# Second attention: the normed rows written by ScalarE, and each preparation step one head later

**Profile.** How to read it: one execution, slowest core, us unless ns; L and a number is a source line. 1 busy time by engine, 2 the same in 40 slices (tenths; PEclk the granted TensorE clock), 3 DMA queues, 4 the chain that set the end, 5 groups by cost and what they waited for, 6 DMA issues and landing times. The chain is left out here.

```text
span 3527.6 us, 74551 instructions
## 1 busy us (share of the span) xinstructions
PE 2931.7 (83%) x23326; PEld 2287.8 (65%) x23328; DVE 2543.1 (72%) x7077; ACT 2031.2 (58%) x4997; POOL 1296.7 (37%) x1568
## 2 busy tenths in 40 slices
PE   5999999999999955999963887787777778548998
PEld 3777777777777733799952665565565666447777
DVE  4999999999999869433336887787777878643444
ACT  3777777777777730455543766676666666413443
POOL 0000000000000021677754666666666767415430
PEclk9999999999999987999976988898889989858999
DMA  3000000000000030111131000000000000201111
GB/s 91 31 28 30 30 27 30 30 28 30 28 30 30 31 102 13 36 48 47 46 88 46 1 2 3 2 2 2 2 2 2 2 2 2 63 40 39 38 39 30
DMA packets 97823, 103.73 MB, mean 29 GB/s; under 512 B 22800, under 2 KB 73104, under 8 KB 96928
## 3 DMA queue, kind: packets, MB, share of 16 engines
q1 hardware_dynamic: 84720, 74.08, 6.8%
q0 software_dynamic: 12832, 26.31, 2.5%
HBM read 78.32 MB, written 22.02 MB: 28 GB/s over the span
## 5 line engine op out<-in xcount | busy, mean ns | idle before, releaser
L567 ACT ACTIVATE PN<-duo,nmax 128x512 f32<-128x512 f32 (+3 forms) x1024 | 526.1, 526 | 298.5 <-DVE nmax L451 295.4
L1620 DVE TENSOR_SCALAR PT<-duo 128x384 int32<-128x384 int32 (+1 forms) x768 | 413.5, 593 | 217.7 <-PE duo L1810 209.9
L451 DVE CUSTOM_DVE_ANT_0 duo<-duo,maskW 128x512 f32<-128x512 f32 (+3 forms) x1024 | 475.0, 514 | 21.6 <-PE duo L633 21.5
L1697 ACT ACTIVATE PT<-PT 128x384 f32<-128x384 f32 (+1 forms) x768 | 373.6, 554 | 186.9 <-DVE PT L1620 186.0
L244 POOL TENSOR_TENSOR rstd<-mv,half 128x4 f32<-128x4 f32 x32 | 32.4, 1014 | 1071.2 <-DVE mv L228 1071.1
L632 PE MATMUL duo<-KH,QS 128*128 128x256 f32 (+2 forms) x1024 | 386.5, 388 | 6.7 <-DVE QS L440 3.3
L647 PE MATMUL duo<-ident,PN 128*128 128x128 f32 x2560 | 348.8, 275 | 1.3 <-DVE PT L474 1.3
L647 PEld LDWEIGHTS duo<-ident,PN 128*128 128x128 f32 x2560 | 288.8, 141 | 68.3 <-issue 45.9
L474 DVE COPY PT<-duo 128x512 f32<-128x512 f32 x384 | 261.8, 682 | 79.9 <-PE duo L647 78.8
L633 PE MATMUL duo<-KL,QS 128*128 128x256 f32 (+2 forms) x1024 | 316.8, 326 | 0.0
L1518 POOL TENSOR_TENSOR PT<-PT,Dg 128x256 f32<-128x256 f32 x256 | 196.0, 766 | 327.7 <-ACT PT L1697 326.8
(11 more groups left out here) (371 smaller groups left out, 7348.0 us busy)
## 6 DMA issues: line engine op xcount, KB each, us to landing
RS<-recd SPq DMA_DIRECT2D x256, 128.0 KB, 2.8
rows<-hn_h SPq DMA_DIRECT2D x32, 256.0 KB, 2.3
yg<-ffn SPq DMA_DIRECT2D x32, 256.0 KB, 3.5
W<-in_w SPq DMA_DIRECT2D x3, 1792.0 KB, 12.4
X<-in_x SPq DMA_DIRECT2D x16, 256.0 KB, 5.4
Y<-in_w SPq DMA_DIRECT2D x2, 2048.0 KB, 9.8
out<-X SPq DMA_DIRECT2D x16, 256.0 KB, 2.3
hg<-rows,idx POOLq DMA_INDIRECT x136, 2.5
```

The lines of the kernel that those rows point to most:

```text
L451: ins = nc.vector.tensor_tensor_reduce(out=tile, in0=tile, in1=maskW[:, (NT - 1 - i) * P:S], scale=-1.0, scalar=-MASKED, op0=ALU.add, op1= ...
L567: ins = act.activation(PN[:, h % 4, pc:pc + (i + 1) * P], bank[(3 * h + k) % SRING][:, c:c + (i + 1) * P], ACT.Exp, bias=nmax[:, h % 2, i: ...
L1620: nc.vector.tensor_scalar(PT[:, h % PRING, c:c + w].bitcast(I32), bank[(3 * h + k) % SRING][:, m:m + w].bitcast(I32), 0x7FFFFFFF, None, AL ...
L1697: act.activation(pt, pt, ACT.Square, bias=POW_EPS * QUARTER, scale=QUARTER).then_inc(s_p, 1)
```

**Old kernel.**

| what | value |
|---|---|
| time, median of 3 executions | 3538.35 us (3527.62 to 3543.2) |
| profiled execution, its own time | 3529.32 us |
| profiled execution, span | 3527.6 us |
| TensorE busy | 2931.7 us, 83% of the span |
| VectorE busy | 2543.1 us, 72% |
| ScalarE busy | 2031.2 us, 58% |
| GpSimd busy | 1296.7 us, 37% |
| mean granted TensorE clock | 0.918 |
| first to last scores of the second attention | 1925.8 to 3013.4 us |

**Task.**

```python
h = _layernorm(x, axis=-1) * (1 + ca) + sa
qkvgr = jnp.einsum('btc,oc->bto', h, W)
log_g = log_sigmoid(qkvgr[..., 3 * C:])            # one gate per head and row
log_G = cumsum(log_g, axis=1)
S = jnp.einsum('bhtd,bhsd->bhts', Q, K)
Z = 2 * log(abs(S) + 1e-07) + log(scale) + log_G[t] - log_G[s]   # causal
P = exp(Z - rowmax)
y = (P @ V) / P.sum(-1)
x = x + ga * y
```

**Change tried.** ScalarE writes the normed rows `xn` in head 2 as four activations with a scale and a bias per row; VectorE computes only the bias, `-mean * rstd`. The slots `XT`, `Z`, `K0`, `Q0` and `VT` move from 2, 3, 4, 8, 12 to 3, 4, 5, 9, 13, and three later steps of the gate keep or come nearer to their old heads. The waits that guard the shared banks follow the new order of the slots.

```diff
@@ -1404,15 +1404,16 @@
             Uo = sb(mem, "Uo", [P, HG1, NT - 1, VW])
             ytmp = sb(mem, "ytmp", [P, NT, D])
             rec = sb(mem, "rec1", [P, H1, NT])
+            shift = sb(mem, "shift1", [P, NT])
             DECAY, OWN, EARLY = bank[3:6]
             MISC = (bank[7], bank[6])
-            XT, Z, K0, Q0, VT, END = 2, 3, 4, 8, 12, 15
+            XT, Z, K0, Q0, VT, END = 3, 4, 5, 9, 13, 15
             (s_in, s_cst, s_nch, s_gch, s_och, s_fch, s_pch, s_var, s_rstd, s_norm, s_xt, s_h, s_z, s_ab, s_mn, s_ez, s_lz, s_g, s_et, s_eg,
              s_en, s_enc, s_kp, s_kh, s_k, s_qp, s_qh, s_q, s_v, s_vc, s_vd, s_qs, s_st, s_mag, s_p, s_dg, s_de, s_pd, s_pv, s_oc,
-             s_ot, s_u, s_y, s_x) = (sem(f"a1_{n}") for n in (
+             s_ot, s_u, s_y, s_x, s_sh) = (sem(f"a1_{n}") for n in (
                  "in", "cst", "nch", "gch", "och", "fch", "pch", "var", "rstd", "norm", "xt", "h", "z", "ab", "mn", "ez", "lz", "g", "et",
                  "eg", "en", "enc", "kp", "kh", "k", "qp", "qh", "q", "v", "vc", "vd", "qs", "st", "mag", "p", "dg", "de", "pd", "pv",
-                 "oc", "ot", "u", "y", "x"))
+                 "oc", "ot", "u", "y", "x", "sh"))
             QUARTER = HD1 ** -0.25
             GLINKS = 7
 
@@ -1534,8 +1535,10 @@
                             ch = Chain(dve, s_nch, NORM_LINKS, b)
                             norm_stats(dve, b, 0, ch, s_var)
                             ch.end()
-                        if slot == XT - 1:
-                            norm_rows(dve, b, s_rstd, s_norm, b + 1)
+                        if slot == 1:
+                            dve.wait_ge(s_rstd, b + 1)
+                            nc.vector.scalar_tensor_tensor(out=shift[:, :], in0=mv[:, :, 0], scalar=-1.0, in1=rstd[:, :],
+                                                           op0=ALU.mult, op1=ALU.mult).then_inc(s_sh, 1)
 
                         if slot == Z:
                             dve.wait_ge(s_ab, b + 1)
@@ -1558,15 +1561,15 @@
                         if slot == Z + 3:
                             link(nc.vector.tensor_tensor_scan(g[:, :], keep[:, :], lz[:, :], 0.0, ALU.mult, ALU.add), 2)
 
-                        if slot == Z + 5:
+                        if slot == Z + 4:
                             if not fresh:
                                 dve.wait_ge(s_dg, (b - 1) * H1)
                             link(nc.vector.tensor_copy(gp[par][:, :], g[:, :]), 3)
-                        if slot == Z + 7:
+                        if slot == Z + 6:
                             link(nc.vector.tensor_tensor(gr[:, :], g[:, :], gp[par][:, :], ALU.subtract), 4)
                             nc.vector.tensor_copy(gp[par][32:64, :], gr[32:64, :])
                             link(nc.vector.tensor_copy(gp[par][64:P, :], gr[64:P, :]), 5)
-                        if slot == Z + 9:
+                        if slot == Z + 7:
                             link(nc.vector.tensor_tensor(gr[64:P, :], gr[64:P, :], gp[par][64:P, :], ALU.subtract), 6)
                             link(nc.vector.tensor_copy(gp[par][64:P, :], gr[64:P, :]), 7)
                             nc.vector.tensor_scalar(gn[par][:, :], gp[par][:, :], -1.0, None, ALU.mult).then_inc(s_g, 1)
@@ -1640,8 +1643,14 @@
                 @block.scalar
                 def _(act):
                     def pre(act, b, par, slot, fresh):
+                        if slot == 2:
+                            act.wait_ge(s_sh, b + 1)
+                            for i in range(NT):
+                                last = act.activation(xn[:, i, :], X[:, bass.ds(b * NT + i, 1), :].rearrange("p o d -> p (o d)"),
+                                                      ACT.Identity, bias=shift[:, i:i + 1], scale=rstd[:, i:i + 1])
+                            last.then_inc(s_norm, 1)
                         if slot == XT:
-                            norm_scalar(act, hT[:, :], s_xt, s_h, b + 1)
+                            norm_scalar(act, hT[:, :], s_xt, s_h, b + 1, MISC[XT % 2])
                         if slot == Z:
                             act.wait_ge(s_z, b + 1)
                             act.activation(lz[:, :], MISC[Z % 2], ACT.Abs).then_inc(s_ab, 1)
@@ -1714,14 +1723,14 @@
                         if slot == XT:
                             pe.wait_ge(s_norm, b + 1)
                             if not (fresh and isinstance(b, int) and b == 0):
-                                pe.wait_ge(s_vc, b)
+                                pe.wait_ge(s_enc, b)
                             for i in range(NT):
                                 last = nc.tensor.transpose(MISC[XT % 2][:, i * P:(i + 1) * P], xn[:, i, :], ident[:, :])
                             last.then_inc(s_xt, 1)
                         if slot == Z:
                             pe.wait_ge(s_h, b + 1)
                             if not (fresh and isinstance(b, int) and b == 0):
-                                pe.wait_ge(s_enc, b)
+                                pe.wait_ge(s_q, b * NG1)
                             nc.tensor.matmul(MISC[Z % 2], Wr[:, :], hT[:, :], start=True, stop=True).then_inc(s_z, 1)
                         if K0 <= slot < K0 + NG1:
                             n = slot - K0
@@ -1747,7 +1756,7 @@
                             last.then_inc(s_v, 1)
                         if slot == END:
                             pe.wait_ge(s_eg, 2 * b + 2)
-                            pe.wait_ge(s_q, (b + 1) * NG1)
+                            pe.wait_ge(s_vc, b + 1)
 
                     def decays(slot):
                         if slot == END:
```

**Predicted.** No engine is full; in the second attention a head ends with whichever wait ends last. 4.4 - 2.9 - 0.9 = 0.6 us, times 15 preparations about 9 us, a little more for TensorE's clock: 3525 us, range 3495 to 3550.

**Outcome.** New time over old: 1.0053, so slower.

| | kernel before | with the change |
|---|---|---|
| median | 3533.97 us (3526.79 to 3545.24, 8 runs) | 3553.25 us (3546.07 to 3560.84, 8 runs) |
| ratio, 95% interval | | 1.0053 [1.0036, 1.007] |
| profiled execution, its own time | 3529.32 us | 3560.84 us |
| first to last pass of the second attention, profiled | 1086.8 us | 1119.1 us |

The change makes the kernel about 19 us slower. The engines' busy times are nearly those of before (VectorE 2547.0 us, GpSimd 1291.6).

What follows compares the result with a forecast made beforehand.

Steps and rivals of the forecast that it cites:

- a sum of 9 us gained: Second attention: net gain 0.6 us a batch, times 15 hidden preparations, about 9 us.
- a little more: Extra gain, given no size, if TensorE, no longer stalled at head 2, keeps its clock.
- VectorE is busy with outputs and the division for 5.86 us: Head 5, order before the change: this VectorE work keeps the 4.5 us from key copy to exponential's end hidden.
- Removing the stall in head 2 gains 4.4 us a batch: Heads 2 to 3: next pass 3.0 us after head 2's, where it took 7.4; gain about 4.4 us a batch.
- ScalarE's two table loads, moved from head 5 to head 6, cost 2.9 us a batch: Head 6 has only 2.3 us of VectorE work beside the logarithm's loads, so VectorE idles about 2.9 us.
- Small reorderings of subtractions cost 0.9 us a batch: Second attention, from the shift by one head: reordered subtractions cost perhaps 0.9 us.
- The forecast's way to a loss: Table loads expose 5 us, not 2.9: loss 1.5 us a batch, about 3560 us; slower by over 0.5%: chance 0.17.

**Why the prediction was wrong.**

The forecast was 3525 us (3495 to 3550), from a sum of 9 us gained and a little more; measured were 3553.25 us against 3533.97, a loss of 19 us.

**The main cause.** The change removes a stall in head 2 and so pushes heads 2 to 4 together. GpSimd, which used to catch up in that stall, then works without a pause into head 5. VectorE's sum of the heads' outputs, with both operands in SBUF, waits there for the end of GpSimd's run: 3.9 us and not 0.7 in every batch of the loop. TensorE needs the sum before it may overwrite the accumulator and idles 3.5 us where it idled 0.6. Behind that wait its granted clock falls to 0.50 (1.2 GHz of 2.4) in 13 of the 14 batches of the loop, where the kernel before had 1.00. In this kernel the slow clock adds 1 us a batch at most: heads 5 to 9 took 15.2 us a batch before the change, 19.5 in the one batch whose clock stayed at 1.00, where ScalarE's table loads show instead, and 19.5 to 20.5 in the others.

Two runs show the cause from two sides. With GpSimd's six products of values and decay moved from head 2 to head 0, so that it is less behind, the changed kernel took 3514.08 us (ratio to the kernel before 0.9956), while the same move in the kernel before changed nothing (3534.34 us, ratio 1.0005). With the sum reading one operand from PSUM, so that it need not wait, the changed kernel took 3499.19 us (ratio 0.99), and heads 5 to 7 fell from 172.8 to 137.9 us in all (136.0 before the change). Part of that second gain lies in heads 9 to 11 and has nothing to do with the change.

The Trainium skill states the contention in "SBUF — State Buffer", section "Who interferes with whom": a VectorE instruction with two SBUF inputs contends with a GpSimd instruction that reads SBUF. The traces agree: 3.9 us with two inputs from SBUF, 0.27 us with one.

Point by point:

- *The step that failed* is the line "VectorE is busy with outputs and the division for 5.86 us" in head 5, taken over unchanged for the new order, with no term for a wait of VectorE on GpSimd. That stretch became 8.0 us, because its sum depends on how far GpSimd is behind, and the forecast never followed GpSimd. With TensorE's wait behind it, heads 5 to 7 cost 36.8 us in the profiled executions; with GpSimd's products moved early they gave 21.4 us instead, and the time fell into the forecast's range.
- *Removing the stall in head 2 gains 4.4 us a batch.* Right in size: 70.0 us in 15 batches between the passes of heads 2 and 3, that is 4.67 a batch. Part of it is TensorE's clock, which the forecast put on top as "a little more": in the three batches before the change in which the clock stayed at 1.00, this stretch took 6.1 us and not up to 7.66. Between heads 3 and 4 another 1.1 us a batch came.
- *ScalarE's two table loads, moved from head 5 to head 6, cost 2.9 us a batch.* Missed. In the changed kernel they cost nothing that can be measured: with the logarithm that brings them put back beside head 5 it took 3554.04 us. TensorE was still busy, late and slow, when ScalarE came out of the loads. The mechanism is real but lay in the shadow of a longer stall: once GpSimd's products were moved, TensorE waited 2 us for ScalarE behind the loads and heads 7 to 9 grew by 20.4 us (1.4 a batch). And it could not then be had back: with the products moved and the logarithm put back as well, the time was 3515.83 us.
- *Small reorderings of subtractions cost 0.9 us a batch.* Probably too low. Heads 12 to 14 lost 8.1 us (0.5 a batch); of the gate's three later steps on VectorE two kept their heads, and the last went one head earlier than before (slot 12 to 11). Heads 7 to 9 still take 27.9 us (1.9 a batch) more than before the change in the run with the products moved and the logarithm put back, where neither the loads nor GpSimd's run into head 5 weigh on these heads. A scan of VectorE that lasts 1.2 us or more moved there from head 7 to head 8; its share was not isolated.
- *Heads 9 to 11* cost another 22.0 us, for which the forecast had no term. VectorE's cast of the gate, just ahead of the next sum, takes 0.9 us and not 0.5, TensorE's wait for that sum grew from 1.9 to 2.3 us or more, and the clock fell in 13 of 15 batches and not in 3. With GpSimd's products moved early half of this loss remains (11.0 us).
- *The forecast's way to a loss* was that the loads expose 5 us. The loss came, by another way.
- *Which part did it.* Moving the slots alone, with the normed rows left on VectorE, gave 3547.39 us: it makes 80.3 of the 86.6 us gained in heads 2 to 4, and most of the loss. The rows on ScalarE add 6.3 us to the gain in heads 2 to 4; their effect on the whole time is not resolved (ratios 1.0041 [1.0027, 1.0054] and 1.0053 [1.0036, 1.007]).

What stays open: the loss in heads 4 to 5 (12.8 us), what the moved scan costs in heads 7 to 9, and why the cast ahead of head 10 became longer. How much the sum from PSUM would give in the kernel before was not tried.

**What to carry to other kernels.**

When a change shortens a stall, ask which other engine used it to catch up, and follow that engine's work forward to the next place where it shares something with the engine on the path. An operation whose end releases another engine should not depend on that: here it was enough to let it read one operand from PSUM, and the wait moved to a division that TensorE does not wait for. A cost that is hidden behind a longer wait is worth nothing until that wait is gone (the table loads: nothing, then 1.4 us a batch), so price costs in the order in which they end and not one by one.

**What the runs showed of the hardware.**

VectorE's sum of two SBUF operands, 0.27 us alone, waited in two ways for a GpSimd that works back to back: to the end of the instruction in progress (0.53 or 0.72 us), or through several instructions to the end of the whole run, 0.13 us behind it (3.9 us, four more instructions; 4.82 us in the last batch of the changed kernel). Offset alone does not decide: in the last batch, where the program is the same, the sum began 0.10 us into the same GpSimd instruction in two kernels and took 4.82 us in one and 0.76 us in the other (the one with the logarithm beside head 5). What decides is not shown. A division with two SBUF operands, 0.69 us alone, waited in the same way: 3.54 us where the sum ahead of it had got through. The section "SBUF: two separate sides" of the Trainium skill's "SBUF — State Buffer" says that the ports are locked for a whole instruction; the traces agree with that as the least wait and show longer ones, and the measurement decides.
